# A transformer layer with attention and soft experts: moving casts and epsilon between engines, spreading row maxima through DRAM, and a new start and plan

**Profiler page.** One profiled execution on the slowest core, in us unless ns is written; L12 is line 12 of the kernel. 1 busy time (PEld: TensorE's weight loads), 2 busy tenths in 40 slices (PEclk: granted clock), 3 DMA queues, 4 the chain that ended last, 5 costly groups with the idle time before them and its releaser, 6 DMA issues.

```text
span 168.4 us, 2897 instructions; the slowest of 8 cores (167.1 to 168.4 us)
## 1 busy us (share of the span) xinstructions
PE 163.2 (97%) x1046; PEld 122.1 (73%) x1046; DVE 149.0 (89%) x259; ACT 133.0 (79%) x147; POOL 16.1 (10%) x24
## 2 busy tenths in 40 slices
PE   6999999989999999999999999999999999999993
PEld 6988787753376745888677867667854878888993
DVE  1779999999999999999999799999999977999624
ACT  3068999999999978999979898789789999954000
POOL 4304700420440000000000000000000000000000
DMA  4989930000000960000000001500005000000002
GB/s 84 132 290 335 172 52 0 0 0 0 6 0 0 251 253 0 0 0 0 0 4 0 0 4 41 208 0 2 0 4 216 33 0 4 2 0 4 0 4 62
DMA packets 5438, 9.10 MB, mean 54 GB/s; under 512 B 432, under 2 KB 3504, under 8 KB 4912
## 3 DMA queue, kind: packets, MB, share of 16 engines
q1 hardware_dynamic: 5424, 8.91, 20.0%
HBM read 8.65 MB, written 0.26 MB: 53 GB/s over the span
## 4 chain that ended last, share of the span: by engine, by line
PE 77%; DVE 10%; DMA 5%; ACT 5%; issue 1%; SPq 1%; DVEq 0%
PE ring L263 15%; PE ring L265 14%; PE ring L264 14%; PE pvb L371 9%; PE ring L449 6%; DMA acc<-phi 5%; PE ring L357 3%; PE bank L390 2%; PE pvb L449 2%; PE bank L403 2%; PE bank L392 2%; PE bank L391 2%; DVE probs L724 1%; DVE W_sb L665 1%; ACT LT L495 1%
## 5 line engine op out<-in xcount | busy, mean ns | idle before, releaser
L565 ACT ACTIVATE E<-ring 128x1024 f32<-128x1024 f32 x56 | 56.4, 1030 | 6.4 <-PE ring L265 6.1
L740 DVE SCALAR_TENSOR_TENSOR acc<-E,acc 128x1024 f32<-128x1024 f32 x48 | 58.4, 1221 | 3.0 <-ACT E L565 1.0
L263 PE MATMUL ring<-phi_h,xT_h 128*128 128x512 f32 x112 | 45.5, 406 | 0.0
L265 PE MATMUL ring<-phi_h,xT_l 128*128 128x512 f32 x112 | 43.8, 391 | 0.0
L264 PE MATMUL ring<-phi_l,xT_h 128*128 128x512 f32 x112 | 43.7, 390 | 0.0
L558 ACT ACTIVATE probs<-ring 128x1024 f32<-128x1024 f32 x32 | 31.1, 1029 | 2.6 <-PE pvb L371 1.5
L263 PEld LDWEIGHTS ring<-phi_h,xT_h 128*128 128x128 f32 x112 | 21.0, 188 | 9.4 <-issue 2.7
L265 PEld LDWEIGHTS ring<-phi_h,xT_l 128*128 128x128 f32 x112 | 21.0, 188 | 4.6
L264 PEld LDWEIGHTS ring<-phi_l,xT_h 128*128 128x128 f32 x112 | 21.1, 188 | 3.8
L371 PE MATMUL pvb<-probs,V 128*32 128x512 f32 x128 | 16.2, 601 | 0.0
L449 PE MATMUL ring<-y,LT 128*128 128x129 f32 x96 | 13.2, 275 | 0.0
(11 more groups left out here) (130 smaller groups left out, 224.5 us busy)
## 6 DMA issues: line engine op xcount, KB each, us to landing
W_sb<-W SPq DMA_DIRECT2D x4, 1024.0 KB, 6.7
W_sb<-x_rest SPq DMA_DIRECT2D x7, 256.0 KB, 7.0
acc<-phi SPq DMA_DIRECT2D x4, 256.0 KB, 7.8
y<-b SPq DMA_DIRECT2D x4, 256.0 KB, 9.7
x<-x_own SPq DMA_DIRECT2D x2, 128.0 KB, 2.6
out<-x SPq DMA_DIRECT2D x4, 64.0 KB, 1.6
work<-wq_t SPq DMA_DIRECT2D x1, 192.0 KB, 5.0
wp<-wp_t SPq DMA_DIRECT2D x1, 64.0 KB, 7.8
```

The costliest lines, as they stand in the source:

```text
L263: nc.tensor.matmul(dst, st_h, mv_h, start=True, stop=False)
L265: return nc.tensor.matmul(dst, st_l, mv_h, start=False, stop=True)
L565: nc.scalar.activation(E[:, d % E_RING, :], src, ACT.Exp).then_inc(ring_read, 1)
L740: nc.vector.scalar_tensor_tensor(out=dst, in0=E[:, d % E_RING, :], scalar=MOST, in1=dst, op0=ALU.min, op1=ALU.add).then_inc(sum_out, 1)
```

**Timings so far.**

| what | value |
| --- | --- |
| median of three runs (range) | 170.84 us (170.15 to 172.43) |
| the profiled execution | 170.17 us, span 168.4 us on the slowest core |
| TensorE busy | 163.2 us, 97% of the span |
| VectorE busy | 149.0 us, 89% |
| ScalarE busy | 133.0 us, 79% |
| GpSimd busy | 16.1 us, 10% |
| one exp of a ring step, ScalarE, 128x1024 | 1030 ns |
| one sum of a ring step, VectorE, 128x1024 | 1221 ns |
| one D step on TensorE | six products of 512 columns, each some 0.23 us in the chain |

**Reference program.**

```python
# x (8, 512, 128), w_qkv (384, 128), w_proj (128, 128), phi (128, 64, 32), W (64, 128, 128), b (64, 128)
xn = (x - mean) / sqrt(var + 1e-5)                       # layer norm without weights
def attention(x):                                        # 16 heads of width 8
    q, k, v = split(x @ w_qkv.T)
    q, k = rms_norm(q), rms_norm(k)
    y = softmax(q @ k.T * 8 ** -0.5) @ v
    Vn = v / max(norm(v), 1e-12)
    y = y - sum(y * Vn) * Vn
    return heads_joined(y) @ w_proj.T
def experts(x):                                          # 64 experts, 32 slots each
    logits = einsum('bmd,dnp->bmnp', x, phi)
    dispatch = softmax(logits, axis=batch)
    combine = softmax(logits, axis=(n, p))
    slots = einsum('bmd,bmnp->bnpd', x, dispatch)
    y = einsum('bnpd,nde->bnpe', slots, W) + b
    return einsum('bnpd,bmnp->bmd', y, combine)
out = x + attention(xn) + experts(xn)
```

**Change tried.** ScalarE instead of VectorE writes the high parts of the stacked queries and keys (`split_high`). GpSimd instead of VectorE adds epsilon to the variance. The low parts of phi for chunks 2 and 3 go from GpSimd to VectorE. phi is laid out in DRAM by chunk, and its first chunk comes in two halves. The row maxima go out to a DRAM line and are read back to all partitions, and ScalarE reorders them, where before VectorE made diagonal tiles, TensorE multiplied them by ones and VectorE copied the result. The warm-up has 10 products for 16, and the plan is in another order, without the fillers (`warm0`, `warm1`) ahead of the first query products.

```diff
...
 SCALE = DH ** -0.5
-WARM_UP, FILLERS = 16, 3
+WARM_UP, FILLERS = 10, 3
 ALIGN = 32
...
 PLAN_TEXT = """
-    stats0 norm0 wq xT0 phi0 stats1 phi1 warm0 warm1 qkv0 stats2 norm1 qkv1 L0 norm2 qkv2 L1 qkv3 rmsA phi2 phi3
-    L2 stats3 xT1 L3 xT2 rmsB L4 norm3 L5 rmsC split0 values L6 D0 D1 xT3 split1 stats4 D2 stackT0 stats5
-    stackT1 L7 stackT2 D3 stackT3 D4 norm4 A0 warm2 A1 norm5 A2 A3 xT4 D5 A4 pv0 stats6 pv1 A5 A6 xT5 norm6 A7
-    A8 pv2 D6 pv3 A9 stats7 A10 max1 xT6 squares D7 yT0 A11 norm7 D8 D9 D10 xT7 A12 max2 A13 pv4 D11 D12 D13
-    max3 D14 max4 A14 A15 max5 pv5 pv6 D15 pv7 A16 A17 Y0 yT1 D16 D17 disp0 D18 D19 max6 Y1 max7 D20 D21 D22
-    disp1 D23 maxT D24 low0 D25 own D26 maxB A18 low1 A19 pv8 D27 D28 D29 disp2 D30 A20 A21 slots0 D31 D32 disp3
-    D33 low2 D34 D35 pv9 y0 A22 A23 D36 D37 D38 sub0 D39 A24 A25 pv10 pv11 yT2 low3 D40 D41 disp4 sub1 D42 A26
-    A27 slots1 D43 D44 D45 D46 A28 A29 pv12 y1 pv13 A30 sub2 A31 disp5 Y2 D47 pv14 low4 pv15 yT3 D48 low5 comb0
-    D49 D50 D51 D52 D53 disp6 D54 Y3 D55 tail comb1 disp7 slots2 C0 low6 y2 C1 low7 comb2 sub3 slots3 C2 fin y3
-    C3 C4 AOT C5 proj out comb3 C6 C7
+    stats0 norm0 wq xT0 phi0 qkv0 qkv1 stats1 phi1 qkv2 qkv3 norm1 stats2 rmsA L0 L1 xT1 norm2 phi2 rmsB phi3
+    values L2 rmsC L3 D0 D1 stats3 xT2 stats4 split0 L4 split1 L5 L6 norm3 stackT0 D2 norm4 stackT1 stackT2 L7
+    stats5 xT3 stats6 stats7 warm0 stackT3 D3 A0 A1 xT4 D4 norm5 D5 A2 pv0 A3 D6 xT5 pv1 norm6 A4 A5 norm7 D7 D8
+    xT6 A6 A7 max1 pv2 D9 A8 xT7 D10 D11 pv3 yT0 A9 A10 max2 D12 squares own D13 max3 D14 D15 D16 A11 D17 disp0
+    D18 D19 D20 pv4 pv5 A12 A13 max4 D21 disp1 low0 D22 warm1 D23 low1 D24 D25 D26 D27 max5 A14 disp2 low2 A15
+    slots0 D28 max6 D29 D30 pv6 A16 A17 pv7 y0 max7 A18 A19 D31 yT1 D32 D33 maxT disp3 D34 D35 D36 D37 D38 pv8
+    A20 A21 Y0 low3 pv9 A22 maxB A23 sub0 Y1 D39 D40 D41 A24 A25 disp4 pv10 pv11 yT2 sub1 D42 slots1 low4 A26
+    disp5 A27 pv12 y1 D43 D44 D45 comb0 D46 low5 D47 D48 D49 Y2 warm2 A28 A29 pv13 A30 A31 sub2 slots2 pv14
+    disp6 low6 pv15 yT3 comb1 D50 Y3 D51 fin D52 D53 D54 D55 tail comb2 y2 C0 C1 C2 disp7 AOT low7 C3 comb3 sub3
+    slots3 C4 y3 C5 proj C6 out C7
 """
...
         inv_Z = sb("inv_Z", [P, TT])
+        max_line = nc.dram_tensor("max_line", (P, TT), F32, kind="Internal").ap()
 
...
         AOT = dx[:, 0].rearrange("p t c -> p (t c)")
-        diag = top[:, 1].rearrange("p (t m) -> p t m", t=TT)
-        max_all = top[:, 0]
+        max_all, max_read = top[:, 0], top[:, 1]
         xn_h, xn_l = xn_split[:, 0], xn_split[:, 1]
...
         wq_out, rms_out, split_out = sem("wq_out"), sem("rms_out"), sem("split_out")
+        high_out = sem("high_out")
         squared_out, lnms_out, guess_out = sem("squared_out"), sem("lnms_out"), sem("guess_out")
-        sum_out, top_out, rmax_out, diag_out = sem("sum_out"), sem("top_out"), sem("rmax_out"), sem("diag_out")
+        sum_out, top_out = sem("sum_out"), sem("top_out")
         vv_out, fin_out, invZ_out, total_out = sem("vv_out"), sem("fin_out"), sem("invZ_out"), sem("total_out")
...
         def _(sp):
+            def spread_maxima():
+                read_done(sp, ("maxT", 0))
+                sp.dma_start(max_line, row_max[:]).then_inc(line_out, 16)
+                sp.wait_ge(line_out, 16)
+                sp.dma_start(max_read, max_line.rearrange("p t -> (p t)").unsqueeze(0).to_broadcast([P, NT])).then_inc(max_in, 16)
+
             for pair in range(2):
...
             sp.dma_start(wq_raw, wq_t).then_inc(wq_in, 16)
+            for half in range(2):
+                sp.dma_start(phi_raw[:, half * CW // 2:(half + 1) * CW // 2], phi_first[half]).then_inc(first_in[half], 16)
             for k in range(OTHERS):
-                if k < CH:
-                    sp.dma_start(phi_raw[:, k * CW:(k + 1) * CW], phi[:, k * CW:(k + 1) * CW]).then_inc(phi_in[k], 16)
+                if 0 < k < CH:
+                    sp.dma_start(phi_raw[:, k * CW:(k + 1) * CW], phi_other[k - 1]).then_inc(phi_in[k], 16)
                 sp.dma_start(x_stage[:, k], x_rest[k].rearrange("(p t) c -> p t c", t=TT)).then_inc(rest_in[k], 16)
...
                 pe.wait_ge(xTh_out, 1)
-                pe.wait_ge(phih_out, 2 * u // SUB + 1)
+                pe.wait_ge(phih_out, u + 1 if u < 2 else u // 2 + 2)
                 for n in range(2):
...
                     nc.tensor.matmul(dst[:, n, :], phi_h[:, s], xT_l[:, 0, :], start=False, stop=False)
-                    pe.wait_ge(phil_out[2 * u // SUB], 1)
+                    pe.wait_ge(phil_out[u // 2], 2 if u == 1 else 1)
                     last = nc.tensor.matmul(dst[:, n, :], phi_l[:, s], xT_h[:, 0, :], start=False, stop=True)
...
                 pe.wait_ge(consts, 2)
-                pe.wait_ge(split_out, 2 * which + 2)
+                pe.wait_ge(split_out, which + 1)
                 for n in range(2):
...
 
-            def maxima_to_all(step):
-                dst = bank_slot(step)
-                pe.wait_ge(consts, 3)
-                pe.wait_ge(diag_out, TT)
-                for t in range(TT):
-                    last = nc.tensor.matmul(dst[:, t * P:(t + 1) * P], ones[:], diag[:, t, :], start=True, stop=True)
-                last.then_inc(bank_filled, 1)
-
             def attention_T(step):
...
             def phi_high(c):
+                if c == 0:
+                    for half in range(2):
+                        s = slice(half * CW // 2, (half + 1) * CW // 2)
+                        act.wait_ge(first_in[half], 16)
+                        copy(phi_h[:, s], phi_raw[:, s]).then_inc(phih_out, 1)
+                    return
                 act.wait_ge(phi_in[c], 16)
...
                      bank_full(step).bitcast(F16)).then_inc(bank_read_act, 1)
+
+            def split_high(which):
+                src = work[:, which].rearrange("p t (h d) -> p (t h) d", d=DH).unsqueeze(2).to_broadcast([P, TT * H, 2, DH])
+                hi = stack[:, which, :, 0:2, :] if which == 0 else stack[:, which, :, 0:4:2, :]
+                act.wait_ge(rms_out, 6 + which)
+                copy(hi, src).then_inc(high_out, 1)
+
+            def maxima_by_tile():
+                act.wait_ge(max_in, 16)
+                copy(max_all.rearrange("q (t p) -> q t p", t=TT), max_read.rearrange("q (p t) -> q t p", t=TT)).then_inc(max_turned, 1)
 
...
                     values()
+                if name == "split":
+                    split_high(n)
+                if name == "maxB":
+                    maxima_by_tile()
                 if name == "rmsA":
...
                             nc.vector.bn_aggr(mean_var[:, 0, t, :], stats[:, 0, t, :]).then_inc(aggr_out, 1)
-                        dve.wait_ge(aggr_out, 2 * pair + 2)
-                        nc.vector.tensor_scalar(mean_var[:, 0, ts, 1], mean_var[:, 0, ts, 1], LN_EPS, None, ALU.add).then_inc(eps_out, 1)
                     return
...
                     nc.vector.bn_aggr(mean_var[:, n, t, :], stats[:, n, t, :]).then_inc(aggr_out, 1)
-                dve.wait_ge(aggr_out, (n + 1) * TT)
-                nc.vector.tensor_scalar(mean_var[:, n, :, 1], mean_var[:, n, :, 1], LN_EPS, None, ALU.add).then_inc(eps_out, 1)
 
...
             def phi_low(c):
-                dve.wait_ge(phih_out, c + 1)
+                if c == 0:
+                    for half in range(2):
+                        s = slice(half * CW // 2, (half + 1) * CW // 2)
+                        dve.wait_ge(phih_out, half + 1)
+                        nc.vector.tensor_tensor(phi_l[:, s], phi_raw[:, s], phi_h[:, s].bitcast(F32), ALU.subtract).then_inc(phil_out[0], 1)
+                    return
+                dve.wait_ge(phih_out, c + 2)
                 s = slice(c * CW, (c + 1) * CW)
...
                 lo = stack[:, which, :, 2:4, :] if which == 0 else stack[:, which, :, 1:4:2, :]
-                dve.wait_ge(rms_out, 6 + which)
-                nc.vector.tensor_copy(hi, src).then_inc(split_out, 1)
-                dve.wait_ge(split_out, 2 * which + 1)
+                dve.wait_ge(high_out, which + 1)
                 nc.vector.tensor_tensor(lo, src, hi, ALU.subtract).then_inc(split_out, 1)
...
                 nc.vector.tensor_reduce(row_max[:], src.rearrange("p (t s) -> p t s", t=TT), axis=AX.X, op=ALU.max).then_inc(bank_read, 1)
-                read_done(dve, step)
-                dve.wait_ge(ident_out, 2)
-                for t in range(TT):
-                    nc.vector.tensor_scalar(diag[:, t, :], ident[:], row_max[:, t:t + 1], None, ALU.mult).then_inc(diag_out, 1)
-
-            def maxima_copy(step):
-                src = bank_full(step)
-                nc.vector.tensor_copy(max_all, src).then_inc(bank_read, 1)
 
             def subtract_max(c):
-                read_done(dve, ("maxB", 0))
+                dve.wait_ge(max_turned, 1)
                 part = LT[:, c * SUB:(c + 1) * SUB, :]
...
                     split_wq()
-                if name == "phi" and n < CH // 2:
+                if name == "phi":
```

(43 more changed lines are left out.)

**After the run.** Slower: a run takes 0.87% more time than it did.

| what | before | after |
| --- | --- | --- |
| median of 20 runs | 170.35 us | 171.79 us |
| ratio of after to before | | 1.0087, 95% interval 1.0068 to 1.0106 |
| the profiled execution: time, span | 170.17, 168.4 us | 172.95, 171.1 us |
| spans of the eight cores | 167.1 to 168.4 us | 168.4 to 171.1 us |
| VectorE, ScalarE busy | 149.0, 133.0 us | 146.2, 136.2 us |

A forecast was written before the change was run, and what follows sets the result against it. The prediction took VectorE to bound mostly until 36.73 us, then TensorE until the tail. Gains of 0.9 + 0.7 + 0.7 + 0.7 = 3.0 us took 170.8 to 167.8 us, between 164.5 and 171.5.

The forecast's parts named there:

- the ones-products: On the chain of waits: the eight products that spread the row maxima go from TensorE, 0.89 us gained, called certain.
- a shorter warm-up: At the start: ten products free TensorE earlier, 1.1 us less a guessed 0.4 for epsilon through GpSimd, 0.7 us gained.
- less work on VectorE: Before the full stage: VectorE loses copies and epsilon additions, 2.1 us, takes low parts of phi, 1.4 us; 0.7 us net.
- a better order: The plan puts the second split ahead of the third difference and its low part; 0.7 us taken as gained.
- the full stage: From 36.73 us, where the chain is TensorE alone until the tail, apart from short ScalarE pieces; beginning it earlier should pay.
- the detour through DRAM: Row maxima written out and read back: should hide, as some five D steps stand between its start and first reader.
- The cold TensorE: After the shorter warm-up: four query products and two logit steps may run at half speed, 4.8 us more, ending at 174.
- The high parts on ScalarE: Before the full stage: VectorE loses two high-part copies of 0.61 us; ScalarE gets two copies of about 1.0 us.
- The low parts of phi: Before the full stage: VectorE takes two low parts of 0.68 us each, counted as 1.4 us lost.

**Why the prediction was wrong.**

The prediction added four gains to 3.0 us: the ones-products that spread the row maxima (0.9), a shorter warm-up (0.7), less work on VectorE (0.7) and a better order (0.7). The kernel went from 170.35 to 171.79 us, 1.4 us slower.

**The main cause, on all cores: the full stage began earlier, but with more left to do.** The step that failed is the rule that the change pays where the full stage begins earlier. Three of the four terms, 2.1 us, were counted as an earlier start in full, and what the new plan leaves for later was put at nothing. In the kernel before, TensorE reached the first transposes of the stacked queries and keys at 27.1 us (mean of the eight cores) and then needed 140.8 us. After, the four undisturbed cores, on which the clock stayed full and nothing came late, reach them at 25.9 us and need 142.7. The new plan leaves one D step (a difference of tokens times phi, six products of 0.23 us, 1.4 us) and one set of token transposes (0.45 us) for later that were done by then before, so the better order, 0.7 us of the sum, is in part only a shift. It also places two more fillers there (products on the identity that compute nothing, 0.67 us a step), which stood ahead of the first query products before; only the ones-products (0.9 us) are gone. By durations that is 2.3 us more. Measured were 1.9: other steps took some 0.4 us longer in their new places, and TensorE's waits in this stretch fell from 0.8 to 0.02 us. A run without the three late fillers gave 0.7 of it back; that the rest is the D step and the transposes follows from the order of the plan and was not run alone. So the undisturbed cores lost 0.6 us instead of gaining 3. With the other two causes below taken out at once, the kernel still took 1.0056 (1.0034 to 1.0077) of the time before, 0.95 us.

**Why less work on VectorE bought so little.** The prediction took the start for VectorE's, as the chain of waits runs through it. But TensorE was nearly full there too: from its first query product to the end it waited 1.1 us in all in the kernel before (mean of the eight cores), so the work of VectorE behind that product held TensorE up by no more than this, and 1.4 us were counted for less work on VectorE and the better order. In fact the waits grew to 1.9 us. TensorE began its query products 1.3 us earlier (7.4 for 8.7 us), and then waited 1.9 us up to the first stack transposes, where it had waited 0.3. What epsilon on GpSimd and the new layout of phi have to do with these waits was not run alone.

**Nor could the old order have kept the gain.** With all new parts in the order of before, the kernel took 1.0103 (1.0083 to 1.0124) of the time before. ScalarE goes through its steps in the order of the plan; it stood still for 1.80 us at the first new copy, and spent 2.1 us on the two. Its first attention exp started 2.0 us later and all cores ended 2.0 us later. That this is the copies, and not another of the new parts, is read from ScalarE's timeline, not from a run of its own. The new order takes back somewhat more than half of this: with the write to DRAM left out and two fillers ahead of the query products its cores ended at 168.8 us in the mean, for 169.9 in the old order and 168.0 before.

**On some cores: the detour through DRAM did not hide.** The prediction said that some five D steps stand before its first reader. The write of 2 KB landed after 2.2 to 5.5 us, depending on the core, the spreading read after another 5.9 to 7.2. Where the two together took 8.7 to 10.3 us, on five cores, ScalarE did not wait for them; at 10.4 to 11.7 us it waited 0.3 to 1.6 us. On the slowest core, which had the slowest write, TensorE waited 1.35 us behind it; the stretch from the transposes of the maxima to the second slots product took 20.86 us there, and 19.23 where nothing was late. With the write left out, this stretch was 19.2 to 19.3 us on all cores. The Trainium skill, page DMA: Bandwidth & Descriptors, section Latency and other measured facts, gives an access to HBM 0.2 us on average and 2 us at high load, and calls it the dominant part of a DMA's fixed cost of about 2 us. The fastest write here, 2.2 us, agrees; at 5.5 us the slowest doesn't, and the measurement decides.

**The cold TensorE, named as the other side, came in a small form.** On three of eight cores the granted clock fell to 0.50 between 10 and 12 us, which is 1.2 GHz for 2.4, after a stretch in which TensorE had stood idle between its first products for 0.9 to 1.4 us. The other five had stood idle as long and kept their clock, so the idle time does not tell which core falls. The three reached the stack transposes 0.7 us later than the others (26.6 for 25.9), where the prediction feared 4.8 us. With two fillers back ahead of the query products no core fell there.

**Why these two count although four of the eight cores have neither:** the slowest of eight cores is the time. Fillers alone left the ratio at 1.0117 (1.0051 to 1.0183), leaving out the write alone at 1.0088 (1.0051 to 1.0124), both together gave 1.0056 (1.0034 to 1.0077): while one of the two causes is left, some core has it. The two together are about 0.5 us of the 1.4; the last interval overlaps a little with that of the changed kernel (1.0068 to 1.0106), so the size is rough.

**The terms one by one.** The ones-products did leave TensorE, but what the new plan put in was longer. For the warm-up the prediction took 1.1 us less 0.4, where its own rows (TensorE free at 7.99 us, the tiles ready at 6.60) give 1.4 for the first figure. The shorter warm-up brought the first transposes from 6.6 to 8.1 us down to 5.2 to 6.0, but TensorE then waited for the normalized tiles (0.42 us) and the split weights (0.47 us), and the first logits started at 10.5 to 11.1 us on cores with full clock, no earlier than before (9.7 to 11.0), as all four query products now stand ahead of them. The high parts on ScalarE were worth 1.2 us in the new order, as forecast: back on VectorE they cost just that (170.0 for 168.8 us in the mean of the cores), though half of it behind the first stack transposes. The low parts of phi were put down as 1.4 us lost; in fact taking them back to GpSimd made the cores 0.7 us slower.

**What to carry to other kernels.**

Judge an earlier start by the work that is left behind it, not by its time: count what each engine still has to do at a fixed point of the plan, before and after. Before counting a gain on another engine, add up the waits of the engine that is full: no more than these can be won from it. Moving work to an engine that takes its steps in a fixed order and is full costs its wait for the data too, not just its duration. And on a chip of eight cores a round trip through DRAM must hide by its slowest landing, as the slowest core is the time.

**What the runs showed of the hardware.**

VectorE's four scalings of 128x128 took 2.94 us instead of 1.10 while GpSimd subtracted two 128x512 tiles (2.54 us), on all eight cores. On core 0 the first two took 1.18 and 1.32 us instead of 0.34, and each ended 0.08 us after one of the subtractions. The Trainium skill, page SBUF — State Buffer, section Who interferes with whom, says that VectorE in a mode with two ports, which `tensor_scalar` can enter, contends with GpSimd: whoever issues first has the shared pair for the whole instruction, and the other stands still. By that rule the scalings waited for the subtractions, and the trace agrees.

In the profiled execution of the changed kernel the write of the maxima took 2.2 to 3.3 us on one core of each pair of neighbours (0 and 1, 2 and 3, ...) and 3.9 to 5.5 us on the other. Why was not tried.

In the kernel with both edits, fillers ahead of the query products and the reading of the maxima moved back, TensorE idled for 1.8 us shortly before 120 us on all eight cores. On three of them the granted clock then fell to half, in the middle of a kernel that had run at full clock, and these ended 1.6 us behind cores 2, 3 and 5, which kept it. With the reading alone moved back, all eight cores idled as long there, and none fell. What decides which core falls is not shown.
